# Residual stream stacked on 128 partitions, means and projections as pairs of tiles in two banks, and the next block's input built at the seventh state

### What does this kernel compute?

```python
def rmsnorm(x, w):
    return x * jax.lax.rsqrt(jnp.mean(x * x, axis=-1, keepdims=True) + EPS) * w

def mamba_mixer(x, in_w, cw, cb, xp_w, dt_w, dt_b, A_log, Dp, out_w):
    xz = x @ in_w
    u, z = jnp.split(xz, 2, axis=-1)
    uc = silu(causal_conv4(u, cw) + cb)                  # depthwise, 4 taps
    x_dbl = uc @ xp_w
    dt_r, Bm, Cm = x_dbl[..., :16], x_dbl[..., 16:32], x_dbl[..., 32:]
    dt = jax.nn.softplus(dt_r @ dt_w + dt_b)
    A = -jnp.exp(A_log)
    y = selective_scan(uc, dt, A, Bm, Cm, Dp)            # h = exp(dt*A)*h + dt*u*B, y = sum_s h*C + D*u, 16 states
    return (y * jax.nn.silu(z)) @ out_w

x = x + mamba2_blocks(groupnorm(x))                      # 2 blocks, 16 states
t = layernorm(x)
hidden, residual = t, None
for i in range(6):
    residual = hidden if residual is None else hidden + residual
    hidden = mamba_mixer(rmsnorm(residual, norm_w[i]), ...)
t = x + rmsnorm(hidden + residual, norm_f_w)
out = t + mixture_of_experts(layernorm(t))               # 8 experts, the best 2 of each token
```

### What does the change do?

R, its squares, scales and projected outputs are held as 128 partitions x 512 elements per image: the first half image on partitions 0 to 63, the second on 64 to 127. A mean over channels is then one matmul with a block-diagonal matrix (`mean_bd`); the output projection is two matmuls into the two partition halves of one bank. z (and dt in m2) are two matmuls from the two row halves into two banks, `pbank` and `qbank`, which the other projections now share in turn. In m1 the scale is taken in slots 1 to 6, GpSimd multiplies R by it into `stage` after state 7, and four DMAs (`block_rows`, issued at slot 13) lay it out as the two shifted copies in `xin`; in m2 the DMAs read R itself and GpSimd's copy is gone. The middle stage and the experts' input use the stacked layout too.

```diff
-        R = sb("R", [C, TOK])
+        R = sb("R", [P, B * HL])
...
-            def shift(ph, m):
-                sp.wait_ge(ph.xp, m.n + 1)
-                sp.dma_start(xp[m.par][C:P, 5:4 + L], xp[m.par][0:C, 4:3 + L]).then_inc((ph.shift0, ph.shift1)[m.par], 16)
+            def block_rows(ph, m):
+                sem = (ph.shift0, ph.shift1)[m.par]
+                if ph.kind == "m1":
+                    sp.wait_ge(ph.xp, m.n + 1)
+                    src = stage
+                else:
+                    sp.wait_ge(ph.res, m.n + 1)
+                    src = image_of(R, m)
+                wait(sp, ph.pre_mm, ph.pre_uses * ((m + -2).n + 1))
+                carry_wait(sp, passed)
+                for h in range(2):
+                    for g in range(2):
+                        o = 4 + g + h * HL
+                        sp.dma_start(xp[m.par][g * C:(g + 1) * C, o:o + HL], src[h * C:(h + 1) * C, :]).then_inc(sem, 16)
...
-                        if s == shift_slot:
-                            if ph.kind == "m1" and not first and left > 0:
-                                shift(ph, q + 1)
-                            if ph.kind == "m2" and left > 1:
-                                shift(ph, q + 2)
+                        if s == 13 and left > 1:
+                            block_rows(ph, q + 2)
...
                 def block_in(m):
-                    wait(pool, ph.pre_mm, ph.pre_uses * ((m + -2).n + 1))
-                    dst = xp[m.par][0:C, 4:4 + L]
-                    src = R[:, bass.ds(m.image * L, L)]
-                    pool.wait_ge(ph.res, m.n + 1)
-                    if ph.kind == "m1":
-                        pool.wait_ge(ph.rstd, m.n + 1)
-                        nc.gpsimd.tensor_tensor(dst, src, rstd, ALU.mult).then_inc(ph.xp, 1)
-                    else:
-                        carry_wait(pool, passed)
-                        nc.gpsimd.tensor_copy(dst, src).then_inc(ph.xp, 1)
+                    pool.wait_ge(ph.rstd, m.n + 1)
+                    before = m + -1
+                    wait(pool, (ph.shift0, ph.shift1)[1 - m.par], 64 * (before.half + 1))
+                    nc.gpsimd.tensor_tensor(stage[:], image_of(R, m), rstd[:], ALU.mult).then_inc(ph.xp, 1)
...
-                in_slot = 15 if ph.kind == "m1" else 6
+                in_slot = 7
...
-                        if left > 1 and s == in_slot:
+                        if m1_kind and left > 1 and s == in_slot:
                             block_in(q + 2)
...
-                nc.gpsimd.tensor_tensor(R[:, b * L:(b + 1) * L], xc[b % 4][:], mrs[b % 2][:], ALU.mult).then_inc(mid_out, 1)
+                nc.gpsimd.tensor_tensor(R[:, b * HL:(b + 1) * HL], xc[b % 4][:], mrs[b % 2][:], ALU.mult).then_inc(mid_out, 1)
...
-                        proj(conv_use + s, [w[0:C, W_Z:W_Z + DI]], [x[0:C, 4 + s * HL:4 + (s + 1) * HL]], s)
+                    def x_halves(o):
+                        proj(0, banks[m_first], [w[0:C, o:o + DI]], [x[0:C, 4:4 + HL]])
+                        proj(1, banks[1 - m_first], [w[C:P, o:o + DI]], [x[C:P, 5 + HL:5 + L]])
+                    if s == 0:
...
+                        pe.wait_ge((ph.shift0, ph.shift1)[m.par], 64 * (m.half + 1))
...
+                        wait(pe, ph.poly, 4 * m.n)
+                        m_first = 0
+                        x_halves(W_Z)
...
-                def block_scale(m, s, post_before):
-                    if s in (11, 12):
-                        h = s - 11
-                        pe.wait_ge(ph.sq, m.n + 1)
-                        bank_free(m, h, post_before)
-                        nc.tensor.matmul(pbank, mean_c[0:C, :], tmp[0:C, h * HL:(h + 1) * HL], start=True, stop=True).then_inc(ph.pre_mm, 1)
+                def block_scale(m, pre_count):
+                    pe.wait_ge(ph.sq, m.n + 1)
+                    wait(pe, ph.pre_ev, pre_count)
+                    wait(pe, ph.m_ev, m.n)
+                    nc.tensor.matmul(pbank, mean_bd[:], tmp[:], start=True, stop=True).then_inc(ph.m_mm, 1)
...
+                    def pair_out(lhsT, rhs):
                         wait(pe, ph.pre_ev, pre_before)
...
+                        for h in range(2):
+                            i = nc.tensor.matmul(pbank[h * C:(h + 1) * C, :], lhsT, rhs[:, h * HL:(h + 1) * HL], start=True, stop=True)
+                        i.then_inc(ph.post_mm, 1)
...
+                        if m1_kind and left > 1 and s == 4:
+                            block_scale(q + 2, U * (q + 1).n + 3)
...
-                    for h in range(2):
-                        i = nc.tensor.matmul(psum[:, 2 * (b % 2) + h, :], mean_c[0:C, :], x1[b % 4][:, h * HL:(h + 1) * HL], start=True, stop=True)
-                    i.then_inc(mid_mean, 1)
+                    nc.tensor.matmul(psum[:, b % 2, :], mean_bd[:], x1[b % 4][:], start=True, stop=True).then_inc(mid_mean, 1)
...
-                nc.vector.tensor_tensor(x1[b % 4][:], x1[b % 4][:], R[:, b * L:(b + 1) * L], ALU.add).then_inc(mid_x1, 1)
+                dve.wait_ge(mid_x[b % 4], 32 * (b // 4 + 1))
+                nc.vector.tensor_tensor(x1[b % 4][:], x1[b % 4][:], R[:, b * HL:(b + 1) * HL], ALU.add).then_inc(mid_x1, 1)
```

More of the change, by code:

```diff
@@ L41, with image_of @@
 V_WIDTH = {k: v + P for k, v in V_DIAG.items()}
+def image_of(R, m):
+    return R[:, bass.ds(m.image * HL, HL)]
 class Item:
@@ L163, in build @@
             small1 = sb("small1", [P, 3, N_M1], to=st)
[L164 to L167, removed]
+            pair = sb("pair", [P, P], to=st)
+            stats = sb("stats", [P, B, 1, 6], to=st)
+            mv = sb("mv", [P, B, 2], to=st)
+            gn = sb("gn", [P, 4, B], to=st)
             iota_u = sb("iota_u", [P, E], U32, to=st)
         with ExitStack() as st:
-            xp = [sb(f"xin{p}", [P, 4 + L], to=st) for p in range(2)]
+            xp = [sb(f"xin{p}", [P, 5 + L], to=st) for p in range(2)]
             us = [sb(f"us{p}", [P, 2, L], to=st) for p in range(2)]
@@ L183, in build @@
             rows = sb("rows", [P, L], to=st)
-            rstd, bcx = rows[0:C, :], rows[C:C + 2 * NS, :]
-            tmp = sb("tmp", [P, L], to=st)
+            bcx = rows[C:C + 2 * NS, :]
+            rstd = sb("rstd", [P, HL], to=st)
+            grstd = sb("grstd", [P, HL], to=st)
+            stage = sb("stage", [P, HL], to=st)
+            tmp = sb("tmp", [P, HL], to=st)
             y1 = sb("y1", [P, L], to=st)
             logs = sb("logs", [P, L], to=st)
-            projd = sb("projd", [C, L], to=st)
+            projd = sb("projd", [P, HL], to=st)
             b_cols = sb("b_cols", [P, P], to=st)
@@ L198, in build @@
         with ExitStack() as st:
[L199 to L202, removed]
+            x1 = [sb(f"x1img{p}", [P, HL], to=st) for p in range(4)]
+            xc = [sb(f"xc_{p}", [P, HL], to=st) for p in range(4)]
+            msq = [sb(f"msq_{p}", [P, HL], to=st) for p in range(2)]
+            mrs = [sb(f"mrs_{p}", [P, HL], to=st) for p in range(2)]
         with ExitStack() as st:
-            xa = [sb(f"xa{p}", [P, HL], to=st) for p in range(2)]
             x1t = [sb(f"x1t{p}", [P, HL], to=st) for p in range(2)]
@@ L295, in __init__ @@
                 self.skipped, self.res = of("skipped"), of("res")
[L297 to L302, removed]
+                self.prod, self.yz, self.chain = of("prod"), of("yz"), of("chain")
+        m2 = Phase("m2", N_M2, 8, 2)
+        m1 = Phase("m1", N_M1, 8, 1)
+        UPDATED_OF = {"m2": 2 * B, "m1": B}
         def g_par(s):
@@ L445, in load_x @@
                 wait(sp, mid_xc, b - 3)
-                sp.dma_start(x1[b % 4][:, :], a["xT"][b]).then_inc(mid_x[b % 4], 16)
+                for h in range(2):
+                    sp.dma_start(x1[b % 4][h * C:(h + 1) * C, :], a["xT"][b][:, h * HL:(h + 1) * HL]).then_inc(mid_x[b % 4], 16)
             for b in range(4):
@@ L516, in _ @@
             nc.gpsimd.memset(mean_c[:], 1.0 / C).then_inc(consts, 1)
[L517 to L520, removed]
+            for shift in (0, C, -C):
+                for half in range(2):
+                    link(nc.gpsimd.affine_select(out=pair[:].rearrange("p (g a) -> p g a", a=2), in_=pair[:].rearrange("p (g a) -> p g a", a=2),
+                                                 compare_op=ALU.not_equal, fill=0.25, base=shift - half, pattern=[[-2, C], [0, 2]],
+                                                 channel_multiplier=1))
             link(nc.gpsimd.affine_select(out=ident[:], in_=ident[:], compare_op=ALU.not_equal, fill=1.0, base=0,
@@ L525, in _ @@
                                              pattern=[[-1, NS], [0, P]], channel_multiplier=1))
+            link(nc.gpsimd.memset(mean_bd[:], 0.0))
+            for h in range(2):
+                link(nc.gpsimd.memset(mean_bd[h * C:(h + 1) * C, h * C:(h + 1) * C], 1.0 / C))
             link(nc.gpsimd.iota(iota_u[:], pattern=[[1, E]], base=0, channel_multiplier=0))
@@ L622, in residual @@
                 def residual(m):
-                    r = R[:, bass.ds(m.image * L, L)]
```

(136 more changed lines are left out.)

139 lines of the change are left out of this document (61 added, 78 removed).

### Where does the old version spend its time?

How to read it: one execution, slowest core, us unless ns; L and a number is a source line. 1 busy time by engine, 2 the same in 40 slices (tenths; PEclk the granted TensorE clock), 3 DMA queues, 4 the chain that set the end, 5 groups by cost and what they waited for, 6 DMA issues and landing times. The chain is left out here.

```text
span 4456.2 us, 41406 instructions
## 1 busy us (share of the span) xinstructions
PE 3790.4 (85%) x9552; PEld 1432.0 (32%) x9552; DVE 3905.1 (88%) x2854; ACT 2378.0 (53%) x2820; POOL 3268.5 (73%) x1794
## 2 busy tenths in 40 slices
PE   3999999987688888888888888888888888886888
PEld 1333333332233333333333333333333333332222
DVE  3999999993599999999999999999999999996655
ACT  2334433323566565666565665655666655563655
POOL 3888888883488888888888888888888888884000
PEclk8999999996799999999999999999999999998999
DMA  4454445542344444444444444444444444442332
GB/s 134 163 167 160 167 162 170 171 153 58 102 155 160 154 156 158 154 160 158 154 155 157 152 162 156 159 150 161 151 161 156 158 153 157 155 154 99 116 130 91
DMA packets 235046, 663.02 MB, mean 149 GB/s; under 512 B 53136, under 2 KB 71312, under 8 KB 234864
## 3 DMA queue, kind: packets, MB, share of 16 engines
q1 hardware_dynamic: 234992, 662.39, 44.6%
HBM read 620.69 MB, written 22.74 MB: 144 GB/s over the span
## 5 line engine op out<-in xcount | busy, mean ns | idle before, releaser
L573 POOL TENSOR_TENSOR prod<-hst,c_sb 128x1024 f32<-128x1024 f32 x1024 | 2407.6, 2355 | 636.2 <-DVE hst L1344 377.6
L1344 DVE TENSOR_TENSOR_SCAN hst<-dA,psum 128x1024 f32<-128x1024 f32 x1024 | 2340.6, 2286 | 89.1 <-DVE psum L1333 27.9
L1049 PE MATMUL psum<-prod,ident 128*128 128x512 f32 x4096 | 1988.7, 609 | 3.2 <-POOL prod L573 3.1
L1333 DVE TENSOR_TENSOR psum<-dtu,psum 128x1024 f32<-128x1024 f32 x1024 | 1240.5, 1211 | 112.8 <-PE psum L1039 112.6
L1049 PEld LDWEIGHTS psum<-prod,ident 128*128 128x128 f32 x4096 | 793.4, 195 | 676.2 <-issue 525.4
L721 ACT ACTIVATE dA<-dt,wpost 128x1024 f32<-128x1024 f32 x768 | 872.8, 1143 | 181.6 <-DVE hst L1344 171.5
L1039 PE MATMUL psum<-bcp,select 128*128 128x512 bf16 x2048 | 629.8, 390 | 307.9 <-DVE hst L1344 282.0
L1076 PE MATMUL psum<-xin,wpre 128*128 128x512 f32 (+1 forms) x960 | 519.2, 651 | 165.9 <-POOL xin L583 135.0
L1039 PEld LDWEIGHTS psum<-bcp,select 128*128 128x128 bf16 x2048 | 146.6, 98 | 1076.1 <-DVE hst L1344 837.2
L767 ACT ACTIVATE raw<-psum 128x512 f32<-128x512 f32 x128 | 76.3, 596 | 644.9 <-PE psum L1076 644.1
L1076 PEld LDWEIGHTS psum<-xin,wpre 128*128 128x128 f32 (+1 forms) x960 | 179.0, 201 | 478.0 <-issue 440.1
(11 more groups left out here) (155 smaller groups left out, 2680.7 us busy)
## 6 DMA issues: line engine op xcount, KB each, us to landing
c_sb<-bc_rows SPq DMA_DIRECT2D x1024, 512.0 KB, 3.7
gbc<-gate_rows SPq DMA_DIRECT2D x64, 512.0 KB, 7.3
xin<-xin SPq DMA_DIRECT2D x64, 255.8 KB, 2.9
wpre<-wall_dram_m SPq DMA_DIRECT2D x48, 322.0 KB, 4.8
bc_rows<-rows SPq DMA_DIRECT2D x64, 128.0 KB, 3.9
wpre<-wall_dram_m SPq DMA_DIRECT2D x16, 386.0 KB, 4.2
b_parts<-b_parts SPq DMA_DIRECT2D x64, 96.0 KB, 3.7
bcp<-b_parts SPq DMA_DIRECT2D x64, 96.0 KB, 3.2
```

The source lines that it names most:

```text
L573: nc.gpsimd.tensor_tensor(prod[g_par(s)][:], hst[s % 4][:], c_sb[s % 4][:], ALU.mult).then_inc(ph.prod, 1)
L1049: i = nc.tensor.matmul(ypsum[:, h, :], ident[:], prod[g_par(s)][:, h * HL:(h + 1) * HL], start=(s == 0), stop=(s == NS - 1))
L1333: nc.vector.tensor_tensor(bbc_flat[g_par(s)], dtu[q.par][:], bbc_flat[g_par(s)], ALU.mult).then_inc(ph.dbu, 1)
L1344: nc.vector.tensor_tensor_scan(hst[s % 4][:], dA[s % 4 if m1_kind else q.par][:], bbc_flat[g_par(s)], 0.0, ALU.mult, ALU.add).then_inc(ph. ...
```

### What were the times without the change?

| what | before |
|---|---|
| time, median of 3 runs | 4459.34 us (4453.94 to 4461.23) |
| the profiled execution: time / span | 4457.95 us / 4456.2 us |
| TensorE matmul busy | 3790.4 us (85%) |
| VectorE busy | 3905.1 us (88%) |
| ScalarE busy | 2378.0 us (53%) |
| GpSimd busy | 3268.5 us (73%) |
| granted TensorE clock, mean | 0.95 |
| DMA | 44.6% of 16 engines' span |

### Faster or slower?

Faster: a run takes 4.1% less time than it did.

The kernel after takes 4275.16 us (median of 4 runs, 4274.45 to 4276.36) against 4458.66 us for the kernel before (median of 4): the ratio is 0.959, with a 95% interval of 0.9573 to 0.9606.

A forecast was written before the change was run, and what follows sets the result against it. The prediction took VectorE to set the pace in Mamba-1, delayed through TensorE's wait for the next input. Gains of 90 + 22 = 112 us gave about 4347 us; it predicted 4350 us, 8 times in 10 between 4315 and 4400.

The forecast's parts named there:

- VectorE sets the pace of the loop: Mamba-1 stage: VectorE fills 1629.7 + 865.5 of 2700 us, waiting 85.3 for TensorE, which waits 125.4 for the input.
- GpSimd's halved operations are off the path: Mamba-1 loop: GpSimd's product shrinks to half of its 2346 ns, but that is off the path.
- TensorE's saved work helps it to catch up: Mamba-1 loop: half the matmuls for the mean and overlapped z halves let TensorE catch up sooner; no size of its own.
- The loop's term: Mamba-1 loop: input staged eight states earlier removes VectorE's wait, 85.3 us of 2700, 92 over the loop, counted as 90.
- The middle stage's term: Middle stage: an image's chain of mostly halved operations falls from 6.82 to some 4 us, giving 22 us over 8 images.
- The step that failed worst: Mamba-2 loop, start and experts: counted at nothing, a few microseconds either way.
- the sum of 112: Whole kernel: 90 us from the Mamba-1 loop plus 22 us from the middle stage, so about 4347 us.
- The way to the other side: Sync queue: four DMAs per item delay C rows 2.5 us in 64 items, losing 160 us, 4507 us; slower 0.07.

### Why was the prediction wrong: the right wait, but too little for it, and the stage starts left out?

The main cause of the measured 183.5 us is the time at which the next item's input reaches TensorE in the Mamba-1 loop. In the kernel before, GpSimd built it after the last of an item's 16 states (state 15). TensorE's program had the next item's first projection (z) from it ahead of the next spread of B over the partitions, which VectorE's next product needs, so TensorE stood for 2.85 us in each item, and VectorE behind it. With GpSimd building it after state 14 and nothing else changed, the kernel before took 4355.42 us, 103 us less, and its 48 items (the Mamba-1 loop) 2799.8 us in place of 2903.8; the whole change brings them to 2796.2. So one state earlier was enough for 104.0 of the loop's 107.6 us. The other 76 us were won outside of the loop, most of them where the prediction counted nothing.

Point by point:

- **That VectorE sets the pace of the loop and loses its time to TensorE's wait for the input: right.** After the change VectorE's wait for the B spread (85.3 us in 2700) and TensorE's for the input (125.4 us) are gone from the trace. The Trainium skill's "Perfetto Trace Analysis", section "Tensor Engine Instruction (MATMUL, LD_WEIGHTS)", says that TensorE's queue may pull weight loads ahead of matmuls, while the other engines keep strict order; the trace agrees in that a B spread that needed nothing of the new input stood behind the z matmuls until these had their input (2.90 us in one item of the kernel before).
- **That GpSimd's halved operations are off the path: right.** With 2.4 us of GpSimd's busy time per item put back into the kernel after, it took 4276.45 us, against 4275.16.
- **That TensorE's saved work helps it to catch up: not borne out in this loop.** With the saved matmuls of z, mean and output put back into the kernel after, its loop took 2796.0 us. Outside of the loop they cost some 8 us: 28.0 against 24.8 us in the middle stage (the layer norm between Mamba-2 and Mamba-1) and 48.1 against 43.0 us from there to the first Mamba-1 product.
- **The loop's term, 90 us, was mis-sized: 107.6 us.** It took VectorE's waits for TensorE at their length; over the whole loop these are 140 waits, 89.3 us in all. But a wait costs more than its own length. A product that waits for nobody starts before the scan ahead of it has ended, by 0.09 us, and takes 1.21 us; one that waits starts after its end and takes 1.23 us. That is 0.11 us more for each, or 15 us in the loop; 89 and 15 are 104, as much as the earlier input alone gave. VectorE's timeline of the kernel before has the two kinds side by side (start us, us, idle time before and what ended it):

```profile
2032.50 2.29 DVE L1344 TENSOR_TENSOR_SCAN hst<-dA,psum 128x1024 f32<-128x1024 f32 x1
2035.05 1.23 DVE L1333 TENSOR_TENSOR psum<-dtu,psum 128x1024 f32<-128x1024 f32 x1 [0.26 <-PE psum L1039]
2036.37 2.29 DVE L1344 TENSOR_TENSOR_SCAN hst<-dA,psum 128x1024 f32<-128x1024 f32 x1
2038.57 1.21 DVE L1333 TENSOR_TENSOR psum<-dtu,psum 128x1024 f32<-128x1024 f32 x1
```

The first product starts 2.55 us after its scan, the second 2.20 us: 0.35 us later for a wait of 0.26.

- **The middle stage's term, 22 us, was nearly right by luck, as its reason was wrong: 26.0 us.** The forecast took an image's 6.82 us for a chain of operations that nearly all halve. It was TensorE's matmuls at half clock: 49.37 us busy of 50.73 at a granted clock of 0.50, the lower of its two levels (1.2 and 2.4 GHz). With VectorE's, ScalarE's and GpSimd's operations halved, but as many matmuls of 64 rows as before, the stage still took 49.7 us.
- **The step that failed worst: the Mamba-2 loop, the start and the experts were counted "at nothing: a few microseconds either way", and the passages into and out of the middle stage stood in no term.** To count nothing was right for the Mamba-2 loop (1.0 us). But the end of the Mamba-2 stage got 7.0 us shorter, the start of Mamba-1, up to its first product, 26.2, the kernel's start 9.2 and the experts 6.6: 49 us, all on the same side. With the loop's 18 us, the middle's 4 and Mamba-2's 1 us that the terms lacked, these make up the 72 us by which the sum of 112 fell short. At the end of Mamba-2, the means and outputs of the last item take 5.6 us in place of 11.1 from TensorE's first matmul to ScalarE's last copy, and GpSimd's sum behind them 1.3 in place of 2.3 us. In the start of Mamba-1 some 8 us are the order of the sync queue: with only the second item's shift moved behind the load of B's parts, the kernel before took 4443.72 us, 15.0 us less, and reached its first Mamba-1 product 8.1 us sooner and its first Mamba-2 product 4.7 us sooner. Some 4 us more are the middle stage's last matmuls, which run on into this stretch at the lower clock: with matmuls of 64 rows put back into the middle stage alone, the start of Mamba-1 took 47.3 us in place of 43.0. The rest of that start, some 14 us, goes with means in one matmul in place of two, halved operations, two banks in place of one and a higher granted clock (0.66 against 0.52); these weren't taken apart, nor were the rest of the kernel's start and the experts.
- **The way to the other side, four DMAs per item delaying the C rows: didn't happen.** In the kernel after, from 1300 to 3900 us, GpSimd's products wait 415.0 us for VectorE's scans, and no wait for a C row is among its waits. The danger of the longer way through the DMAs showed only with a late start: with the input staged after state 15 the kernel after took 4542.43 us, and TensorE waited 6.0 us per item for them.

### What carries over to other kernels?

Before an engine's work is cut or repacked, look which single wait its program order turns into a delay for the bottleneck, and try moving the producer alone: here one state gave 103 us, and all the rest of the change 3.6 us in the loop. Count a wait of the bottleneck by its length plus the overlap that it breaks, 0.11 us each here. And price the passages between stages apart: one of them got 26 us shorter here, 8 of these by the order of one DMA queue, though the loop behind it had no use for the saved work.

### What was not expected of the hardware?

In a stretch that held only matmuls of 64 rows TensorE's granted clock stayed at 0.50, its lower level of 1.2 GHz, though TensorE was busy for 48.00 of 48.00 us. With the same number of matmuls of 128 rows in the same place the mean granted clock was 0.90: it began at the lower level and rose to the higher one, 2.4 GHz, and the matmuls came to start every 0.86 us in place of every 1.71 us. The kernel before, with only matmuls of 64 rows in its middle stage, showed the first there (0.50), too. The Trainium skill's "TensorE: Matmul & The Clock Gate", section "Part 1: The HAM clock gate (the "warmup" mystery)", says that the clock is throttled by default and that "activity releases the throttle". No release came in the 48 us of 64 rows, and the stage took 49.7 us where the one of 128 rows took 28.0; here the measurement decides. Only these stretches of fp32 matmuls show it, and nothing here does for other shapes and types or for row pairs that run side by side.
